# The last group's first feed-forward and third norm among the expert products of the group ahead

## What was changed

The last turn now ends behind `b_gate`, and a new order, `last_joint_steps`, takes what was left of it together with the start of the old tail (`b_g2` to `b_q1`). The second norm's pieces stand among the up products, the last group's hidden units among the last up products, `b_g2`, `b_down2`, the third norm, `k1`, `v1` and `q1` among the down products. The `b_warm` of that stretch are gone. The last group's hidden units lie in `qT`, its second turned norm in `lat_hi`, `lat_lo`; its `g2`, `down2`, `k1`, `v1`, `xT1`, `q1` have banks 0, 1 and 4, and `c3T` follows `s2` in bank 4 in the last turn.

```diff
+        last_hid2 = [qT[:, i, :] for i in range(UNITS)]
...
-        tail_use("g2", 7)
-        for name, bk in STEP_B_BANKS:
-            tail_use(name, [3, 4, 0, 1][name[1]] if name[0] == "v1" else bk)
+        for name, bk in [("g2", 0), ("down2", 1), ("k1", 1), (("v1", 0), 0), (("v1", 1), 1), (("v1", 2), 0), (("v1", 3), 1), (("xT", 1), 4), ("q1", 4)]:
+            tail_use(name, bk)
...
+        last_uses = [(name, k) for name, k in uses if name != "c3T"]
+        last_uses.insert(last_uses.index(("s2", 4)) + 1, ("c3T", 4))
...
+        def hid2_of(t):
+            return last_hid2 if in_tail(t) else hid2
+
+        def norm_of(t, w):
+            return (lat_hi, lat_lo) if in_tail(t) and w == 0 else (xt_hi, xt_lo)
...
-            yield from [*[("b_g2", i) for i in range(UNITS // 2)], ("b_warm", 3, 2), ("b_down2",),
-                        ("b_ln3_stats",), ("b_k1",), ("b_v1", 0), ("b_ln3",), ("b_warm", 15, 2), ("b_turn3",), ("b_v1", 1), ("b_v1", 2), ("b_kmask",), ("b_q1",), ("b_v1", 3),
-                        ("b_warm", 2, 2)]
...
+        def last_joint_steps():
+
+            before, last = {"b": G - 2, "a": G - 1, "n": None}, {"b": G - 1}
+            up = [("b_up4", i) for i in range(EB + 2 * SB)]
+            yield before, [up[0], ("a_x1",), up[1], ("b_gate_turn",), up[2], up[3], ("a_ln2",), up[4], ("b_gate_pick",), up[5], up[EB], up[EB + 1]]
+            yield before, [("a_turn2",), up[EB + 2], up[EB + 3], ("a_s2",), ("a_up2", 0), ("a_up2", 1), ("b_dT",), ("a_up2", 2), up[6], ("a_up2", 3), up[7]]
+            yield before, [("a_up2", 4), ("b_bc", 0), ("b_scale", 0), ("b_scale", 1), *[("a_up2", j) for j in range(5, UNITS)], ("a_c3",), ("a_gather",)]
+            yield before, [("b_scale", 2), ("b_scale", 3), ("b_down4", EB), ("b_down4", EB + 1)]
+            yield last, [("b_g2", 0)]
+            yield before, [("b_down4", 0)]
+            yield last, [("b_g2", 1)]
+            yield before, [("b_down4", 1)]
+            yield last, [("b_g2", 2)]
+            yield before, [("b_bc", 1), ("b_scale", 4), ("b_down4", 2)]
+            yield last, [("b_g2", 3)]
+            yield before, [("b_scale", 5), ("b_scale", 6), ("b_down4", 3)]
+            yield last, [("b_down2",), ("b_ln3_stats",)]
+            yield before, [("b_scale", 7), ("b_down4", 4), ("b_down4", 5)]
+            yield last, [("b_k1",), ("b_v1", 0), ("b_ln3",)]
+            yield before, [("b_down4", 6), ("b_down4", 7)]
+            yield last, [("b_v1", 1), ("b_turn3",), ("b_kmask",)]
+            yield before, [("b_out",)]
+            yield last, [("b_v1", 2), ("b_v1", 3), ("b_q1",)]
...
             schedule(steps(), {"n": 1, "a": 0, "b": None})
-            for t in range(G - 1):
+            for t in range(G - 2):
                 schedule(steps(), {"n": t + 2 if t + 2 < G else None, "a": t + 1, "b": t})
+            schedule(steps(last=True), {"n": None, "a": G - 1, "b": G - 2})
+            for groups, order in last_joint_steps():
+                schedule(order, groups)
             schedule(tail_steps(), {"n": None, "a": None, "b": G - 1})
...
             def b_scores(t, b):
                 if b == 0:
                     wait(pe, "kmask_ready", t, 2)
                     wait_all_moved(pe, ["q1", ("xT", 1), ("v1", 1)], t)
+                    if in_tail(t):
+                        wait_moved(pe, "down4", t - 1)
```

More of the change, by code:

```diff
@@ L281, in gated_layers @@
         for turn in range(G + 1):
-            for name, k in (uses if turn < G else tail_uses):
+            for name, k in (uses if turn < G - 1 else last_uses if turn < G else tail_uses):
                 t = turn if of_a(name) else turn - 1
@@ L415, in gated_layers, with steps @@
         block = es.enter_context(nc.Block())
-        def steps():
+        def steps(last=False):
             yield ("a_xb",)
@@ L448, in steps, with end_of_attention @@
                     yield ("b_exp", b + 1)
-            yield from end_steps()
-        def end_steps():
+            yield from end_of_attention()
+            if not last:
+                yield from end_of_turn()
+        def end_of_attention():
             yield from [("b_merge",), ("a_spread", 0), ("a_spread", 1), ("a_spread", 2), ("a_spread", 3), ("b_merge_turn",)]
@@ L455, in end_steps, with end_of_turn @@
             yield ("b_gate",)
+        def end_of_turn():
             for i, name in enumerate(up4_order):
@@ L514, in schedule @@
                     t = groups[name[0]]
-                    if t is not None and name in pieces and not (name in SETUP and groups["b"] is not None):
+                    if t is not None and name in pieces and not (name in SETUP and groups.get("b") is not None):
                         pieces[name](t, *more)
@@ L889, in split_turned @@
                 wait(dve, "xt_hi_ready", t, w + 1 + later(u))
-                split(xt_lo[:, n], bank(name, t)[:, 0:n.stop - n.start], xt_hi[:, n]).then_inc(moved_of(name, t), 1)
+                hi, lo = norm_of(t, w)
+                split(lo[:, n], bank(name, t)[:, 0:n.stop - n.start], hi[:, n]).then_inc(moved_of(name, t), 1)
             def a_ln2(t):
@@ L913, in b_down2 @@
                 wait(dve, "xbias_ready", t, 1)
-                residual(t, x2, "down2", 2, xbias).then_inc(moved_of("down2"), 1)
+                residual(t, x2, "down2", 2, xbias).then_inc(moved_of("down2", t), 1)
             def a_c3(t):
@@ L1150, in turned @@
                 wait_full(act, name, t)
-                act.copy(xt_hi[:, n], bank(name, t)[:, 0:n.stop - n.start]).then_inc(sems["xt_hi_ready"], 1)
+                act.copy(norm_of(t, w)[0][:, n], bank(name, t)[:, 0:n.stop - n.start]).then_inc(sems["xt_hi_ready"], 1)
             def a_turn2(t):
@@ L1158, in a_up2 @@
                     wait_full(act, "s2", t)
-                act.activation(hid2[i], bank("s2"), ACT.Relu, scale=fcol[:, 0, i:i + 1], bias=up2_c[:, i:i + 1])\
+                act.activation(hid2_of(t)[i], bank("s2"), ACT.Relu, scale=fcol[:, 0, i:i + 1], bias=up2_c[:, i:i + 1])\
                     .then_inc(sems["hid_ready"] if i < UNITS - 1 else moved_of("s2"), 1)
@@ L1174, in b_k1 @@
                 wait_full(act, "k1", t)
-                act.activation(k1[:], bank("k1")[:, 0:ROWS], ACT.Identity, bias=cols[:, 5:6]).then_inc(moved_of("k1"), 1)
+                act.activation(k1[:], bank("k1", t)[:, 0:ROWS], ACT.Identity, bias=cols[:, 5:6]).then_inc(moved_of("k1", t), 1)
             def b_kmask(t):
@@ L1189, in b_q1 @@
                 wait_full(act, "q1", t)
-                act.activation(q1_of(t), bank("q1"), ACT.Identity, bias=cols[:, 4:5]).then_inc(moved_of("q1"), 1)
+                act.activation(q1_of(t), bank("q1", t), ACT.Identity, bias=cols[:, 4:5]).then_inc(moved_of("q1", t), 1)
             def b_exp(t, b):
@@ L1416, in a_s2 @@
                 wait_free(pe, "s2", t)
-                product(bank("s2"), win_hi[:].rearrange("p s m -> p (s m)"), win_lo[:].rearrange("p s m -> p (s m)"), xt_hi[:], xt_lo[:])\
+                product(bank("s2"), win_hi[:].rearrange("p s m -> p (s m)"), win_lo[:].rearrange("p s m -> p (s m)"), norm_of(t, 0)[0][:], norm_of(t, 0)[1][:])\
                     .then_inc(full_of("s2"), 1)
@@ L1428, in b_g2 @@
                     r = slice(M * (i % 2), M * (i % 2) + M)
-                    last = pe.matmul(bank("g2", t)[r, :], w2blk[:, i, :], hid2[i], start=(i < 2), stop=(i >= UNITS - 2))
+                    last = pe.matmul(bank("g2", t)[r, :], w2blk[:, i, :], hid2_of(t)[i], start=(i < 2), stop=(i >= UNITS - 2))
                 if part == UNITS // 2 - 1:
@@ L1439, in b_down2 @@
                 for b in range(GB):
-                    last = pe.matmul(bank("down2")[:, b * D:(b + 1) * D], g2[:, b * N:(b + 1) * N], wout_s[:], start=True, stop=True)
-                last.then_inc(full_of("down2"), 1)
+                    last = pe.matmul(bank("down2", t)[:, b * D:(b + 1) * D], g2[:, b * N:(b + 1) * N], wout_s[:], start=True, stop=True)
+                last.then_inc(full_of("down2", t), 1)
             def a_c3(t):
@@ L1452, in b_k1 @@
                 wait_free(pe, "k1", t)
-                product(bank("k1")[:, 0:ROWS], qk1_hi[:, 1, :], qk1_lo[:, 1, :], c3_hi[:], c3_lo[:]).then_inc(full_of("k1"), 1)
+                product(bank("k1", t)[:, 0:ROWS], qk1_hi[:, 1, :], qk1_lo[:, 1, :], c3_hi[:], c3_lo[:]).then_inc(full_of("k1", t), 1)
             def b_turn3(t):
@@ L1460, in b_q1 @@
                 wait_free(pe, "q1", t)
-                product(bank("q1"), qk1_hi[:, 0, :], qk1_lo[:, 0, :], xt_hi[:], xt_lo[:]).then_inc(full_of("q1"), 1)
+                product(bank("q1", t), qk1_hi[:, 0, :], qk1_lo[:, 0, :], xt_hi[:], xt_lo[:]).then_inc(full_of("q1", t), 1)
             def b_v1(t, b):
```

## What the kernel has to compute

```python
def reference(x, ctx, g_xattn, g_ffn, ...):
    x = x + tanh(g_xattn[0]) * xattn0(layernorm(x), ctx)   # 16 heads of 64, scores clipped, softmax, Wo
    x = x + tanh(g_ffn[0])   * ffn0(layernorm(x))          # s = x@Win+bin; relu(s*W1+b1); sum with W2; @Wout
    x = x + tanh(g_xattn[1]) * xattn1(layernorm(x), ctx)   # 16 heads of 8, strided keys, Wo
    x = x + tanh(g_ffn[1])   * ffn1(layernorm(x))          # 16 experts, top 2, plus a shared gated MLP
    return x
```

## Baseline

| | |
|---|---|
| time, median of 3 runs | 434.08 us (432.41 to 434.56) |
| the profiled execution's own time | 434.07 us |
| its span | 432.3 us |
| PE busy | 385.1 us, 89% |
| DVE busy | 292.6 us, 68% |
| ACT busy | 227.6 us, 53% |
| POOL busy | 86.4 us, 20% |
| chain that ended last | PE 61%, DVE 17%, POOL 8%, ACT 6%, issue 5% |

### Its profile

The page is one execution under the profiler, slowest core; times in us unless marked ns, Lnnn a source line. Parts: engine busy times, 40 slices in busy tenths (PEclk is TensorE's granted clock), DMA queues, the critical chain, the costliest instruction groups (busy, mean ns, idle before and its releaser), DMA issues.

```text
span 432.3 us, 9104 instructions
## 1 busy us (share of the span) xinstructions
PE 385.1 (89%) x3564; PEld 311.3 (72%) x3564; DVE 292.6 (68%) x923; ACT 227.6 (53%) x400; POOL 86.4 (20%) x178
## 2 busy tenths in 40 slices
PE   0699879589999999999999999999999999988786
PEld 0487668467787778877777778877877787756676
DVE  3734655457787968775878769667669685588654
ACT  2547341594666427766655257945664265235531
POOL 4874200404020023121200105040000231400100
PEclk9999899689999999999999999999999999999999
DMA  6811000200000000110000000000000000000000
GB/s 193 217 42 50 2 3 0 71 0 1 2 3 2 2 1 24 29 44 2 2 2 2 2 0 24 26 0 2 2 3 2 0 3 24 2 0 2 1 2 26
DMA packets 16722, 8.77 MB, mean 20 GB/s; under 512 B 4760, under 2 KB 16424, under 8 KB 16552
## 3 DMA queue, kind: packets, MB, share of 16 engines
q1 hardware_dynamic: 16680, 8.19, 6.9%
HBM read 7.14 MB, written 1.05 MB: 19 GB/s over the span
## 4 chain that ended last, share of the span: by engine, by line
PE 61%; DVE 17%; POOL 8%; ACT 6%; issue 5%; DMA 1%; SPq 0%; POOLq 0%; DVEq 0%
PE ps L1591 8%; PE ps L1251 7%; PE ps L1258 7%; PE ps L1255 6%; PE ps L1252 6%; PE ps L1342 5%; PE ps L1395 4%; PE ps L1371 4%; PE ps L1502 3%; DVE b_nrm L884 3%; PE ps L1483 3%; PE ps L1359 3%; ACT probs L1139 2%; POOL b_rs L699 2%; DVE xs L859 2%
## 5 line engine op out<-in xcount | busy, mean ns | idle before, releaser
L697 POOL TENSOR_TENSOR b_rs<-b_mv,eps 128x4 f32<-128x4 f32 (+1 forms) x13 | 2.6, 200 | 243.3 <-DVE b_mv L878 243.3
L1145 ACT COPY qT<-ps 128x512 f32<-128x512 f32 x32 | 18.7, 585 | 44.8 <-PE ps L1371 44.8
L836 DVE TENSOR_SCALAR probs<-probs 120x512 f32<-120x512 f32 x64 | 25.9, 424 | 23.3 <-ACT probs L1139 21.5
L1591 PE MATMUL ps<-down_w,hid 128*128 128x128 f32 x320 | 40.2, 278 | 0.0
L1591 PEld LDWEIGHTS ps<-down_w,hid 128*128 128x128 f32 x320 | 37.7, 191 | 1.7 <-issue 0.7
L1139 ACT ACTIVATE probs<-ps 120x512 f32<-120x512 f32 x64 | 33.2, 598 | 3.3 <-PE ps L1342 3.3
L1231 ACT ACTIVATE hid<-ps 128x512 f32<-128x512 f32 (+1 forms) x50 | 25.4, 512 | 15.4 <-PE ps L1255 13.6
L1371 PEld LDWEIGHTS ps<-probs,v 120*64 120x64 f32 x512 | 28.5, 139 | 6.9 <-issue 6.9
L1395 PE MATMUL ps<-wo_s,qT 128*128 128x128 f32 x256 | 32.0, 279 | 0.6 <-DVE qT L855 0.6
L1342 PE MATMUL ps<-qT,kT 64*120 64x128 f32 x512 | 32.2, 275 | 0.0
L1371 PE MATMUL ps<-probs,v 120*64 120x128 f32 x512 | 32.1, 279 | 0.0
(11 more groups left out here) (268 smaller groups left out, 930.2 us busy)
## 6 DMA issues: line engine op xcount, KB each, us to landing
c_in<-in_ctx_dram SPq DMA_DIRECT2D x8, 240.0 KB, 3.2
x_in<-in_x_dram SPq DMA_DIRECT2D x4, 256.0 KB, 2.6
kT<-in_L_xattn_Wkv_dram SPq DMA_DIRECT2D x1, 1024.0 KB, 8.6
hid<-in_L_ffn_w_dram SPq DMA_DIRECT2D x2, 512.0 KB, 5.1
out_dram<-xs SPq DMA_DIRECT2D x3, 256.0 KB, 2.3
kT<-in_L_xattn_Wq_dram SPq DMA_DIRECT2D x1, 512.0 KB, 6.5
wo_s<-in_L_xattn_Wo_dram SPq DMA_DIRECT2D x1, 512.0 KB, 7.0
hid<-in_L_ffn_sfc_dram SPq DMA_DIRECT2D x3, 128.0 KB, 4.8
```

Of the source, the lines that this page charges most:

```text
L836: dve.tensor_scalar(probs[:, c], probs[:, c], EXP_LOW, EXP_HIGH, ALU.max, ALU.min).then_inc(sems["p_ready"], 1)
L1591: last = pe.matmul(bank(name, t)[:, j * D:(j + 1) * D], hid[:, i, b * N:(b + 1) * N], down_w[:, i, :], start=(i == EB and j == 0), stop=(i ...
```

## A guess before measuring

TensorE bounds the 37.6 us stretch by order, not work; waiting on ScalarE, down2 ends at 371.7 us against 370.3, scores start 1.4 us later, and an Exp load may add tenths: 435.7 us, between 431.5 and 438.5.

## Timing with the edit

Run time went up by 1.1%.

The kernel after takes 438.18 us (437.11 to 440.62, 4 runs) against 433.85 us of the kernel before beside it: a ratio of 1.0112, 95% interval 1.0058 to 1.0166. The profiled execution took 437.21 us.

The account below looks back on a forecast made before the run.

Parts of the forecast that it names:

- TensorE's gaps come back as waits for ScalarE: Last turn's up products to the tail's scores: ScalarE's work and product waits end the last Relu 18.7 us in, at 360.8.
- the second norm's Exp, now between two Silus, makes a second table load: Between the fourth and fifth Silu: Exp's table load, then Silu's again behind it, two loads totalling 2.6 us on ScalarE.
- an Exp load ahead of the softmax costs some tenths: Before the tail's softmax: Exp's table must be loaded again, which may cost some tenths of a us.
- the sum from the last Relu to the end of `down2`: TensorE behind the last Relu: transposes 0.6, six down products 5.4, g2 3.58, broadcast 0.3, down2 1.07; ends at 371.7 us.
- the third norm's chain follows down2 as before: From down2's end to the tail's scores: third norm, transposes, q1 and evictions take 9.5 us, as before.
- ScalarE might keep pace and the time be 428.5 us: Same stretch: no wait at bank 4, TensorE near 30 us plus about 2 of waits; faster by over 0.5%: chance 0.20.

## Review

### Why the direction was right and the size wrong

The forecast was 435.7 us, 0.4% slower, and 1.1% was measured; its chances put "slower by over 0.5%" no higher than "within 0.5%", 0.40 each.

The main cause is one wait and the half clock behind it. After the change TensorE waits 3.4 us to transpose the last group's context, because that result was given PSUM bank 4 behind the product of the second norm (`s2`), and ScalarE reads this bank with eight Relus one after the other. TensorE takes its work in the listed order, so the experts' down products behind the transposes waited too, though they do not need the context: with the context in another bank they ran before the last Relu had ended. With the context in bank 1, and nothing else changed, the kernel took 433.73 us, a ratio to the kernel before of 1.0000 [0.9972, 1.0029], where the change as made took 438.18 us, 1.0112 [1.0058, 1.0166]. The stretch from the first up product of the last turn to the first scores of the tail went from 42.48 to 37.02 us; before the change it was 37.63. Of these 5.46 us the wait itself is 3.4; most of the rest is the half clock behind it.

- **That TensorE's gaps come back as waits for ScalarE: right.** Of its waits in the stretch, 3.4, 2.0 and 1.6 us are for ScalarE. The last Relu was forecast 18.7 us behind the first up product, and ended at 359.25 - 340.50 = 18.75 us. That the sum fits so closely is luck in part: ScalarE was busy for 15.2 us, where 15.9 were summed, and idle for 3.55, where 2.8 were allowed.
- **That the second norm's Exp, now between two Silus, makes a second table load: right.** Two loads of 1.28 us stand on the chain, and TensorE waits 2.0 us behind them. Without that Exp the stretch is 2.42 us shorter (1.64 with the context in bank 1), but the wait for bank 4 stays at 3.37 us: the loads are a second cost, not the root. The Trainium skill, "ScalarE: Activation LUTs", section "What ACT_TABLE_LOAD costs", gives about 1283 ns for a load and 1380 ns of drain for each switch of sets. The trace agrees with the load; of the drain it shows nothing, as the Silu's table load ends at 347.69 us and its Silu starts at 347.71. The measurement decides: the loads of the two switches cost 2.6 us here.
- **That an Exp load ahead of the softmax costs some tenths: wrong.** That load starts at 382.89 us and ends at 384.17, while ScalarE waits for the scores anyway, until 386.68; from the first scores on the kernel takes 52.5 us, against 52.6 before.
- **The step that failed: the sum from the last Relu to the end of `down2`.** Behind the last Relu stand the context's transposes, six of the experts' down products, the four pairs of `g2` (the feed-forward's sum with W2) between them, a broadcast, and `down2` (its product with Wout). The prediction took them at the rates of the kernel before: 10.9 us, so `down2` would end 29.6 us into the stretch. It ended at 373.74 - 340.50 = 33.24 us, 3.6 us later. Two terms were missing. The first, about 2.4 us, is the clock: TensorE, idle for most of the 5.4 us before, was granted 0.50, half of 2.4 GHz. The transposes took 1.03 us (0.6 were summed), two down products 3.43 us (1.8) and the first `g2` pair 1.30 us (0.9). In the one profile with unread products in TensorE's three gaps the clock stayed at 1.00 and the stretch was 2.37 us shorter. The second, about 1.1 us, is the alternation, by the rows alone and not by a run of its own: a down product between `g2` pairs takes 1.09 us, against 1.79 / 2 = 0.9 where two follow each other, and a `g2` pair 1.01 us instead of 0.9, over four and three of them. The kernel before showed it too: two down products that stood alone there took 1.10 and 1.09 us, and the sum used the rate of four in a row.
- **That the third norm's chain follows down2 as before: right.** From the end of `down2` to the scores 9.24 us passed; 9.5 were summed.
- **That ScalarE might keep pace and the time be 428.5 us, the rival to the forecast: this did not happen.** Even with both causes taken out, the context in bank 1 and no Exp, the time was 432.15 us, 0.9952 [0.9917, 0.9987] of the kernel before; its stretch of 35.38 us still holds waits of 1.6 and 0.8 us for ScalarE and 0.7 for VectorE.

With the failing sum 3.6 us short and the norm chain 0.3 us long, the stretch was forecast 1.4 us longer and was 4.85 us longer. The medians moved by 4.3 us, from 433.85 to 438.18, where 1.6 were forecast; the two profiled executions differ by 3.1 only, as the stretch begins 1.55 us earlier in the one after.

The Trainium skill, "TensorE: Matmul & The Clock Gate", section "What's actually happening", says that the clock is passed at half or in full by how busy TensorE has been of late; the rows of this change agree, 0.50 behind the idle piece and 1.00 again from 365.15 us on, though not behind every wait, as the last section tells.

### What to carry to other kernels

When a piece of work is moved, price its place in the order of each engine, and ask of each buffer it writes whose last reader must finish first: a result put behind a tile that eight instructions read one by one held up work that needed none of them, and another free bank gave all of it back. When the moved piece carries a table load, count the functions on both sides of its new place. And a forecast that holds an idle piece of several microseconds on TensorE needs a term for the half clock that may follow it, 2.4 us here, as a range and not as a sure cost. Where products of two shapes alternate, take the rate from a row in which they alternate.

### What was not expected of the hardware

The fall of the clock did not belong to one wait, nor to the length of one. At a wait near the start of the kernel, which the change leaves as it was, the clock fell behind 2.68 us of waiting in the profile before (0.50 from 46 to 48 us) and stayed at 1.00 behind 3.00 us in the profile after. A wait of 1.40 us in the tail stands in all seven profiled kernels; a fall to 0.50 followed it in three, in one of which no wait had been filled, and none followed in the other four, the kernel before and the kernel after among them. And with the longest wait of the stretch (3.4 us) filled by unread products, the clock fell at the 2.0 us wait behind the table loads, at which it had not fallen before, although that wait comes ahead of the filled one. So one execution of a program shows a fall where another shows none, and one profile does not price it. What decides is left open by these runs.

This bears on what filling is worth. In the one profile with all three waits filled the clock stayed at 1.00 in the stretch, which took 40.11 us against 42.48; by the times, 1.0103 [1.0082, 1.0125] of the kernel before against 1.0112 [1.0058, 1.0166] unfilled, it is open whether any of the 2.37 us was kept. Taking the wait away by the bank was worth 5.46 us of the stretch, and over ten runs it showed in the time.
